# Second attention: group 0 summed, measured and normalised alone, the layernorm scales in three batches, two values spread by TensorE, k ahead of q

### Which function is being tuned?

```python
def _layernorm(x, axis=-1, eps=1e-05):
    m = jnp.mean(x, axis=axis, keepdims=True)
    v = jnp.var(x, axis=axis, keepdims=True)
    return (x - m) / jnp.sqrt(v + eps)
...
            qkv = x @ W_qkv.T
...
            q = (jax.nn.elu(q) + 1.0) * scale
            k = jax.nn.elu(k) + 1.0
...
            def step(carry, inp):
                S, Z = carry
                qi, ki, vi = inp
                attn = jnp.einsum('bhld,bhmd->bhlm', qi, ki) * causal
                num = jnp.einsum('bhlm,bhme->bhle', attn, vi) + jnp.einsum('bhld,bhde->bhle', qi, S)
                den = attn.sum(-1) + jnp.einsum('bhld,bhd->bhl', qi, Z)
                S = S + jnp.einsum('bhmd,bhme->bhde', ki, vi)
                Z = Z + ki.sum(axis=2)
                return ((S, Z), (num, den))
...
    x = x + _L0_ffn_ref(_layernorm(x, axis=-1), ...)
    x = x + _L0_attn_b_ref(_layernorm(x, axis=-1), L0_attn_b_W_qkv, L0_attn_b_W_out)
    x = x + _L0_ffn_ref(_layernorm(x, axis=-1), ...)
```

### Which lines change?

- Group 0 is added by DVE, its statistics, its scales and its normalised tiles are made before anything of another group; POOL adds groups 1 to 7. The second accumulator is loaded into the buffer of the table (tbf), not into the arena.
- The scales come in three batches: group 0 (with ACT's square root), groups 1 to 3, and groups 4 to 7. The last two take an inverse square root from a guess by bit shift and three polishing steps on DVE alone (18 small operations). The statistics of groups 4 to 7 are taken between the first scans of group 0, and their scales after the first scan of group 1.
- TensorE spreads parts 0 and 1 of group 0's v with two more matmuls, ACT copies them to VR; the DMA loads parts 2 to 7 only. The weights for this are laid out by ACT in the mixture before.
- Group 0's k is projected, put through exp and taken ahead of its q. An exp on one column is put early on ACT.

```diff
@@ -171,7 +171,7 @@
         above = sb("above", [P, P], F16)
-        acc1 = arena[:, off[0]:off[0] + NT * D].rearrange("p (t w) -> p t w", w=D)
+        acc1 = tbf[:, 0:NT * D].rearrange("p (t w) -> p t w", w=D)
         G16 = carve(NE * CAP // 2).bitcast(F16).rearrange("p (e s) -> p e s", e=NE)
@@ -225,10 +225,16 @@
         v_stored, qk_cleared = sem("v_stored"), sem("qk_cleared")
+        v_wide, v_spread = sem("v_wide"), sem("v_spread")
+        BY_PE, WIDE_BANK = 2, (1, 7)
         vr_in = [sem(f"vr_in{i}") for i in range(HD)]
...
         BY_POOL = (2, 4, 6, 7)
+
+        def vr_loads(n, i):
+
+            return 16 * (n + 1 - (i < BY_PE))
@@ -388,7 +394,7 @@
-            def replicate(n, values, i):
+            def replicate(values, i):
@@ -397,14 +403,12 @@
                 sp.wait_ge(v_kept, n + 1)
-                if n == 0:
-                    replicate(0, vT[:, 0, :], 0)
                 sp.dma_start(vd[n], vT[:, n % 2, :]).then_inc(v_stored, 16)
                 sp.wait_ge(v_stored, 16 * (n + 1))
-                for i in range(1 if n == 0 else 0, HD):
+                for i in range(BY_PE if n == 0 else 0, HD):
                     if n >= 1:
                         sp.wait_ge(state_ready, (n - 1) * HD + i + 1)
-                    replicate(n, vd[n], i)
+                    replicate(vd[n], i)
             feed(1)
@@ -492,7 +496,7 @@
                 pool.wait_ge(zeroed, 16 * NG)
-                pool.wait_ge(shift_ready, 2 * f + 1)
+                pool.wait_ge(shift_ready, 3 * f + 1)
                 pool.tensor_copy(ident16, ident[:, :]).then_inc(ident16_ready, 1)
@@ -563,7 +567,7 @@
                     return
-                for g in range(1, NG, 2):
+                for g in range(1, NG):
                     t = slice(g * TPG, (g + 1) * TPG)
@@ -573,8 +577,7 @@
                 if n == 0:
-                    pool.wait_ge(x_ready, HALF_NG)
-                    pool.wait_ge(x_ready_pool, HALF_NG)
+                    pool.wait_ge(x_ready_pool, NG - 1)
                     pool.memset(qk, 0.0).then_inc(qk_cleared, 1)
@@ -596,7 +599,7 @@
-                        pool.wait_ge(vr_in[j], 16 * (n + 1))
+                        pool.wait_ge(vr_in[j], vr_loads(n, j))
                         pool.wait_ge(k_even_ready, n + 1)
@@ -617,9 +620,9 @@
-            def root(run):
+            def root(run, tiles=slice(0, NT)):
                 act.wait_ge(vp_ready, run + 1)
-                nc.scalar.activation(s_rt, s_vp, ACT.Sqrt).then_inc(root_ready, 1)
+                nc.scalar.activation(s_rt[:, tiles], s_vp[:, tiles], ACT.Sqrt).then_inc(root_ready, 1)
@@ -730,7 +733,7 @@
                                          ).then_inc(tab_normed, 1)
-                act.wait_ge(shift_ready, 2 * f + 1)
+                act.wait_ge(shift_ready, 3 * f + 1)
                 act.wait_ge(zeroed, 16 * NG)
@@ -753,6 +756,10 @@
                     nc.scalar.activation(WV.rearrange("p (e h) -> p e h", e=HD), wqkv[:, 2, :].rearrange("p (h e) -> p e h", h=NH), ACT.Copy)
+                    for i in range(BY_PE):
+                        e = 2 * (i % 4) + i // 4
+                        nc.scalar.activation(XX[:, i, :].rearrange("p (h a) -> p h a", a=HD),
+                                             wqkv[:, 2, :].rearrange("p (h e) -> p h e", e=HD)[:, :, e:e + 1].to_broadcast([P, NH, HD]), ACT.Copy)
                     nc.scalar.activation(spread_heads.rearrange("p (e h) -> p e h", e=HD),
@@ -770,19 +777,18 @@
             feed(0)
-            root(2)
+            root(2, slice(0, TPG))
+            nc.scalar.activation(nrm[:, 3:4], ident[:, 0:1], ACT.Exp)
+
             def norm(n):
-                if n >= 2:
-                    act.wait_ge(transposed, NG + n - 1)
+                act.wait_ge(shift_ready, 2 if n < NK else 3)
+                act.wait_ge(transposed, NG + n - 1)
                 for t in range(TPG):
...
                 last.then_inc(normed, 1)
-
-            act.wait_ge(shift_ready, 2)
-
@@ -838,19 +844,26 @@
             for n in range(NG + 1):
-                if n < NG:
+                if n == 0:
+                    exp_min(k_prod, 5, exk, k_ready, k_neg, k_exp, n)
+                    exp_min(q_prod, 6, exq, q_ready, q_neg, q_exp, n)
+                elif n < NG:
                     exp_min(q_prod, 6, exq, q_ready, q_neg, q_exp, n)
                     exp_min(k_prod, 5, exk, k_ready, k_neg, k_exp, n)
-                    if n:
-                        keep_v(n)
+                    keep_v(n)
                 else:
                     nc.scalar.activation(nrm[:, 3:4], ident[:, 0:1], ACT.Sqrt)
-                if n + 2 < NG:
+                if n and n + 2 < NG:
                     norm(n + 2)
...
                     keep_k_even(n)
+                if n == 0:
+                    for i in range(BY_PE):
+                        act.wait_ge(v_wide, i + 1)
+                        nc.scalar.activation(VR[:, i, :], ps[:, WIDE_BANK[i], :], ACT.Copy).then_inc(v_spread, 1)
+                    norm(2)
                 if n + 1 < NG:
@@ -1144,8 +1157,6 @@
                 pe.wait_ge(normed, NORMED[2] + m + 1)
-                pe.wait_ge(x_ready, HALF_NG)
-                pe.wait_ge(x_ready_pool, HALF_NG)
                 if m >= 1:
@@ -1170,6 +1181,10 @@
                 nc.tensor.matmul(ps[:, 2, :], WV, xT[:, m * GW:(m + 1) * GW], start=True, stop=True).then_inc(v_prod, 1)
+
+            def spread_values(i):
+
+                nc.tensor.matmul(ps[:, WIDE_BANK[i], :], XX[:, i, :], xT[:, 0:GW], start=True, stop=True).then_inc(v_wide, 1)
@@ -1215,6 +1230,10 @@
                 pe.wait_ge(rs_ready, n + 1)
+                if n == 0:
+                    pe.wait_ge(x_ready, 1)
+                else:
+                    pe.wait_ge(x_ready_pool, n)
                 nc.tensor.matmul(ps[:, 7, :], ident[:, :], xs[:, n * TPG:(n + 1) * TPG, :].rearrange("p t d -> p (t d)"),
@@ -1228,8 +1247,10 @@
             project_v(0)
+            project_k(0)
             project_q(0)
-            project_k(0)
+            for i in range(BY_PE):
+                spread_values(i)
             for n in range(NG + 2):
@@ -1274,23 +1295,38 @@
-            def scales(run, mul, eps):
+            def variances(mul, eps, t):
                 V.settle()
-                V.did(tt(s_d, bst[:, :, 1], bst[:, :, 4], ALU.subtract))
-                V.did(tt(s_w, bst[:, :, 2], bst[:, :, 5], ALU.add))
-                V.step(tt(s_mean, bst[:, :, 1], bst[:, :, 4], ALU.add))
-                V.did(nc.vector.tensor_scalar(s_mean, s_mean, 0.5, None, ALU.mult))
-                V.step(tt(s_d, s_d, s_d, ALU.mult))
-                V.step(nc.vector.scalar_tensor_tensor(s_w, s_d, P / 4.0, s_w, ALU.mult, ALU.add))
-                nc.vector.tensor_scalar(s_vp, s_w, mul / P, eps, ALU.mult, ALU.add).then_inc(vp_ready, 1)
+                V.did(tt(s_d[:, t], bst[:, t, 1], bst[:, t, 4], ALU.subtract))
+                V.did(tt(s_w[:, t], bst[:, t, 2], bst[:, t, 5], ALU.add))
+                V.step(tt(s_mean[:, t], bst[:, t, 1], bst[:, t, 4], ALU.add))
+                V.did(ts(s_mean[:, t], s_mean[:, t], 0.5, None, ALU.mult))
+                V.step(tt(s_d[:, t], s_d[:, t], s_d[:, t], ALU.mult))
+                V.step(stt(s_w[:, t], s_d[:, t], P / 4.0, s_w[:, t], ALU.mult, ALU.add))
+                return ts(s_vp[:, t], s_w[:, t], mul / P, eps, ALU.mult, ALU.add)
+
+            def polish(t):
+
+                V.step(stt(s_q[:, t], s_r[:, t], -0.5, s_r[:, t], ALU.mult, ALU.mult))
+                V.step(tt(s_q[:, t], s_q[:, t], s_vp[:, t], ALU.mult))
+                V.step(stt(s_r[:, t], s_q[:, t], 1.5, s_r[:, t], ALU.add, ALU.mult))
+
+            def scales(run, mul, eps, t=slice(0, NT)):
+
+                variances(mul, eps, t).then_inc(vp_ready, 1)
                 dve.wait_ge(root_ready, run + 1)
-                V.step(nc.vector.reciprocal(s_r, s_rt))
-
-                V.step(tt(s_q, s_r, s_r, ALU.mult))
-                V.step(tt(s_q, s_q, s_vp, ALU.mult))
-                V.step(nc.vector.tensor_scalar(s_q, s_q, -0.5, 1.5, ALU.mult, ALU.add))
-                V.step(tt(s_r, s_r, s_q, ALU.mult))
+                V.step(nc.vector.reciprocal(s_r[:, t], s_rt[:, t]))
+                polish(t)
+
+            def scales_alone(mul, eps, t):
+
+                V.step(variances(mul, eps, t))
+                guess = s_q.bitcast(U32)[:, t]
+                V.step(ts(guess, s_vp.bitcast(U32)[:, t], 1, None, ALU.logical_shift_right))
+                V.step(ts(s_r.bitcast(U32)[:, t], guess, -1.0, float(0x5F3759DF), ALU.mult, ALU.add))
+                for _ in range(3):
+                    polish(t)
@@ -1609,23 +1645,28 @@
                     return
-                for g in range(NG):
-                    t = slice(g * TPG, (g + 1) * TPG)
-                    if g % 2:
-                        dve.wait_ge(x_ready_pool, g // 2 + 1)
-                    else:
-                        dve.wait_ge(x_in[g], ACC_LOADED)
```

(37 more changed lines are left out.)

### Where does the old version spend its time?

One profiled execution on the slowest core, in us unless ns is written; L12 is line 12 of the kernel. 1 busy time (PEld: TensorE's weight loads), 2 busy tenths in 40 slices (PEclk: granted clock), 3 DMA queues, 4 the chain that ended last, 5 costly groups with the idle time before them and its releaser, 6 DMA issues.

```text
span 661.3 us, 8235 instructions
## 1 busy us (share of the span) xinstructions
PE 388.6 (59%) x2258; PEld 274.4 (41%) x2258; DVE 462.2 (70%) x1476; ACT 222.9 (34%) x539; POOL 352.3 (53%) x384
## 2 busy tenths in 40 slices
PE   3887748046332496687006888898943319776630
PEld 3554414034211395567002455555521117765630
DVE  6688999996887653437093989999788885434340
ACT  2576200016662142123005454444267412322200
POOL 6027990002110577888331798988741026887753
PEclk9999788558555599989556587889875558989985
DMA  6790000006013123333834665676160502333321
GB/s 154 302 350 2 0 0 1 0 1 191 1 53 106 41 59 45 47 45 35 195 80 116 171 161 144 169 190 159 40 191 0 159 15 51 50 45 46 45 22 18
DMA packets 57579, 57.84 MB, mean 87 GB/s; under 512 B 6464, under 2 KB 44992, under 8 KB 56256
## 3 DMA queue, kind: packets, MB, share of 16 engines
q1 hardware_dynamic: 42816, 46.79, 24.5%
q0 software_dynamic: 12288, 9.45, 10.4%
q10 hardware_dynamic: 2432, 1.11, 0.7%
HBM read 39.24 MB, written 17.83 MB: 86 GB/s over the span
## 4 chain that ended last, share of the span: by engine, by line
DVE 31%; PE 21%; POOL 16%; issue 14%; DMA 11%; ACT 3%; SPq 1%; DVEq 1%; ACTq 0%; POOLq 0%
DVE arena L1263 12%; POOL acc L544 6%; DMA out<-arena,idx 5%; POOL out L544 4%; DVE arena L1268 3%; DVE tk L1268 3%; POOL tb L606 2%; PE ps L960 2%; PE ps L1129 2%; DVE bst L1275 2%; DMA acc<-arena,idx 2%; POOL arena L531 2%; PE ps L1063 2%; DVE arena L1267 1%; PE ps L1190 1%
## 5 line engine op out<-in xcount | busy, mean ns | idle before, releaser
L531 POOL DMA_INDIRECT arena<-tab,idx x64 | 63.1, 986 | 68.5 <-DVE idx L1267 49.6
L767 ACT ACTIVATE arena<-ps,b 128x256 f32<-128x256 f32 x128 | 50.2, 476 | 134.8 <-PE ps L1129 134.8
L1263 DVE TENSOR_TENSOR arena<-ps,arena 128x256 f32<-128x256 f32 (+1 forms) x74 | 30.9, 427 | 91.9 <-DMA out<-arena,idx 40.9
L1129 PE MATMUL ps<-arena,f1w 128*128 128x256 f32 x256 | 69.9, 422 | 19.4 <-DVE arena L1267 13.8
L606 POOL TENSOR_TENSOR tb<-arena 128x512 f32<-128x512 f32 x64 | 70.5, 1124 | 13.2 <-PE ps L1190 13.1
L1139 PEld LDWEIGHTS ps<-f2w,arena 128*128 128x128 f32 x512 | 64.3, 198 | 4.2 <-issue 2.0
L1139 PE MATMUL ps<-f2w,arena 128*128 128x128 f32 x512 | 64.2, 280 | 1.8 <-DVE arena L1268 1.8
L1129 PEld LDWEIGHTS ps<-arena,f1w 128*128 128x128 f32 x256 | 51.0, 210 | 29.3 <-DVE arena L1267 15.3
L544 POOL DMA_INDIRECT out<-arena,idx x32 | 51.1, 1596 | 22.6 <-DMA out<-arena,idx 12.4
L1263 DVE TENSOR_TENSOR arena<-arena 128x256 f32<-128x256 f32 (+22 forms) x109 | 56.8, 554 | 2.2
L544 POOL DMA_INDIRECT acc<-arena,idx x32 | 50.5, 1580 | 9.8 <-issue 7.9
(11 more groups left out here) (288 smaller groups left out, 999.6 us busy)
## 6 DMA issues: line engine op xcount, KB each, us to landing
arena<-vd SPq DMA_DIRECT2D x63, 256.0 KB, 4.9
tab<-tb SPq DMA_DIRECT2D x8, 640.0 KB, 6.1
f1w<-in_f1T SPq DMA_DIRECT2D x4, 1024.0 KB, 12.0
f2w<-in_f2T SPq DMA_DIRECT2D x4, 1024.0 KB, 13.9
acc<-tb SPq DMA_DIRECT2D x8, 256.0 KB, 19.0
arena<-in_f2b SPq DMA_DIRECT2D x2, 1024.0 KB, 5.7
acc<-xs SPq DMA_DIRECT2D x8, 256.0 KB, 6.1
xs<-acc SPq DMA_DIRECT2D x8, 256.0 KB, 5.5
```

The source lines that it names most:

```text
L531: pool.indirect_dma_start(out=XE[:, e % RX, h, :], out_offset=None, in_=tab[f], in_offset=bass.IndirectOffsetOnAxis(ap=idx[:, i:i + 1], ax ...
L767: last = nc.scalar.activation(hT[:, e % 2, t, :], ps[:, 2 * (e % 2) + t // 2, (t % 2) * CAP:(t % 2 + 1) * CAP], ACT.Gelu, bias=b1[:, e, t: ...
L1129: last = nc.tensor.matmul(ps[:, 2 * (e % 2) + t // 2, (t % 2) * CAP:(t % 2 + 1) * CAP], f1w[:, e, t * P:(t + 1) * P], xeT[:, e % 2, :], st ...
L1263: return nc.vector.tensor_tensor(o, a, b, op)
```

### How fast was the old version?

| | |
|---|---|
| median of 3 runs | 662.01 us (661.01 to 663.97) |
| the profiled execution | 663.17 us, span 661.3 us |
| PE busy | 388.6 us (59%) |
| DVE busy | 462.2 us (70%) |
| ACT busy | 222.9 us (34%) |
| POOL busy | 352.3 us (53%) |
| chain that ended last, by engine | DVE 31%, PE 21%, POOL 16%, issue 14%, DMA 11% |
| DVE bn_stats (L1275), 128x128 | 277 ns each, 128 of them |

### What did the forecast say?

One chain with little overlap, from the second accumulator's landing to POOL's first product, was taken as the bound, with DVE setting the pace from there. The sum 8 - 2 - 1.5, about 4.5 us, gave 657.5 us, range 652.5 to 662.

### What happened to the run time?

New time over old: 0.9933, so faster.

The changed kernel takes 657.31 us (median of 6 runs, 656.17 to 658.47) against 661.88 us for the kernel before on the same chip (6 runs). The ratio is 0.9933, with a 95% interval of 0.9916 to 0.995: 4.6 us, or 0.7%, faster.

A forecast was written before the change was run, and what follows sets the result against it.

The forecast's parts named there:

- The two large terms of the sum: Up to POOL's first product 8 us won; in the attention's first turns 2 and 1.5 us given back on DVE.
- the first term: Start of the attention: POOL's first product moves from 362 to about 354, 8 us earlier.
- Group 0 is ready 9.7 us earlier, less 3 us for POOL beside DVE: Before the attention: normalising starts near 335.6, 9.7 us earlier; eight two-input operations waiting 0.4 us each cost 3 us.
- From the copy of v to POOL's product 11.5 us stay, shorter by 1: Start of the attention: the 11.5 us interval up to part 2 over DRAM stays, shorter by two DMA issues, about 1 us.
- Statistics of two groups cost 2 us in turn 0: DVE after part 2: statistics of two groups still to be taken there cost it 2 us.
- The late scales cost 1.5 us in turn 1, thanks to slack: First turn of group 1: eighteen operations for groups 4 to 7, 3.7 us with the shift, cost 1.5 us given some slack.
- the strongest way to the other side: Late scales: fourteen two-input operations wait about 0.9 us each for POOL, 12.6 us not 1.5, kernel 668.5 us; slower by over 0.5%: 0.09.

### Why was the prediction right, and which of its steps were not?

The time and the direction were right: 657.5 us were forecast and 657.31 measured. The two large terms of the sum also came out, about 8 us of head start (8.8 us by the absolute times of POOL's first product with a part of v, 362.09 to 353.30) less 3.5 us given back (3.4). Inside the first term two steps missed and cancelled, one 2 us too good and one 3.3 us too bad, so it is luck that the time came out within 0.2 us; that group 0 starts earlier, and that part of it is given back in the first two turns, is what was forecast.

The main cause: the way from the landed accumulator to the attention's first scan became 8.4 us shorter (31.2 to 22.8 us from DVE's add of group 0). With group 0 summed, measured and normalised ahead of the rest its normalising starts 5.0 us sooner after that add, and the way from there to the first scan lost 3.4 us more, mostly because the store of v no longer stands behind another copy in its queue. Then 3.4 us are paid back in the first two turns, and everything behind keeps its length (92.0 us to the end of the attention, 179.3 against 179.5 us for the last mixture). That is 5.0 us by the traces and 4.6 us by the medians. Turn 0 is here from the first scan to POOL's denominator product of group 1, turn 1 from there to that of group 2.

TensorE's clock does not explain it: up to the first scan it was granted 0.55 before and 0.59 after, and behind the two turns 0.87 and 0.89, with the same 92.0 us; in turn 0 it was granted 0.50 before and 0.71 after, and turn 0 became longer.

**Group 0 is ready 9.7 us earlier, less 3 us for POOL beside DVE.** Missed by 2 us: DVE's operations between the statistics and the normalising were put at 3.3 us (about fifteen of them, and ACT's square root) and 3 us of waiting, which gave 338.6 us for the normalising; it started at 340.62. They are eleven and the root. With POOL's adds held back they took 2.1 us, with the adds beside them 8.2, so the wait is 6.1 us, twice the forecast. In the trace each waiting operation ends where one of POOL's adds of 1.22 us ends. The forecast let only operations with two SBUF inputs wait; the trace shows 1.19 us for a TENSOR_SCALAR of 4 columns with one input as well, while bn_stats (0.87 us for four) and the reciprocal (0.18 us) did not wait. The Trainium skill, "GPSIMD Engine Reference", section "Specifications", says that the SBUF interfaces are shared with VectorE and that instructions with two SBUF inputs or in a 2-port performance mode contend. By the Trainium skill, "VectorE: DVE Perf Modes", section "Mode 2×_2P — use both read ports for one tensor", an fp32 tensor_scalar from SBUF to SBUF can run in such a mode. The trace agrees, with 1.19 us for both kinds.

**Taking that wait away does not help.** With POOL's adds held until group 0 was normalised, it was normalised 3.7 us after the add instead of 9.8, and the kernel took 659.04 us, a ratio of 0.9951 (0.9925 to 0.9976), no faster than the changed one. The first three of the same small operations for groups 1 to 3 took 2.77 us there instead of 0.36, and they stand ahead of DVE's first operation on k in the attention.

**From the copy of v to POOL's product 11.5 us stay, shorter by 1.** Missed: it became 7.2 us (346.06 to 353.30), 4.3 shorter, and it is another path: before, POOL waited for the load of part 2 (2.21 us), after, the product follows POOL's denominator product at 352.18, which had waited for DVE and not for a DMA. The store of v had stood behind a direct copy of part 0 in the same queue and took 5.0 us to land; without the copy it takes 2.0. The forecast counted only the issue times of two DMAs. The kernel with group 0 alone, and its v and q, k as before the change, stood at a ratio of 1.0013 (0.9993 to 1.0033); with the copy taken away, so that all parts came from DRAM, it took 659.08 us, a ratio of 0.9964 (0.9945 to 0.9983), and its first scan came 23.0 us after the add, against 22.8 in the changed kernel. So, by the medians, it is mostly the free queue that TensorE's two spread parts buy; the matmuls as such were worth 0.2 us at the first scan in these traces. What else lies between 0.9964 and 0.9933 (the intervals overlap) the traces show in turn 1, 19.4 against 17.3 us, where one late operation waited for POOL and TensorE had the lower clock; no run takes these two apart.

**Statistics of two groups cost 2 us in turn 0.** Nearly right in size, not in place: the forecast had part of the statistics ahead of POOL's first product, but all four groups of late statistics, 3.4 us of DVE, came after the first scan. Turn 0 grew by 2.4 us, from 11.9 to 14.3. In the kernel with group 0 alone it went back from 14.3 to 11.8 when they were left out.

**The late scales cost 1.5 us in turn 1, thanks to slack.** Right in kind: turn 1 grew by 1.0 us, from 16.3 to 17.3, though they take 3.5 us of DVE; without them it took 16.6. They ran from 369.69 to 373.2, inside the 3.88 us in which POOL waited for TensorE, and POOL started again at 373.61. So the strongest way to the other side, each of fourteen operations waiting 0.9 us for POOL, did not come true. POOL missed the late operations by 0.4 us only, but more than that stands in its way. In three variants (POOL's adds held back, group 0 alone, and that with all parts from DRAM) POOL started earlier within the turn; it had one product to do and then waited 1.5 to 1.9 us for DVE's next scan, so one late operation took 0.85 us longer and the others nothing. Turn 1 took 18.1 to 19.4 us there.

**Neither half does it alone.** Group 0 alone, with the v and k part undone, took 663.75 us, a ratio of 1.0013: its 5.5 us at the first scan are paid back by 2.4 and 2.0 us of postponed work, and when that work was left out the same kernel took 657.39 us (0.9927). The v and k part alone took 661.57 us (0.9982). So the first explanation held after the result, that group 0's earlier start is nearly the whole gain, fell. At the end of the attention the traces give 0.4 us for the first half and 2.1 to 3.8 us for the second (the smaller by absolute times, the larger counted from the add), of 5.0 for both together; the 0.8 to 2.5 us between lie in how they meet. One microsecond of it is seen: the late scales cost 1.0 us in the full change and 2.0 us with group 0 alone. The scatter between executions is as large as the remainder, so its size stays open. What putting k ahead of q brings was not tried by itself, nor the new buffer of the second accumulator and the early exp, which were in every kernel with group 0 alone.

### What carries over to other kernels?

Work that is taken off a start-up path isn't gone: ask where it lands, and whether that engine has slack there; here a head start of 5.5 us was worth nothing by itself, since the postponed work fell on DVE, which is busy 15.3 of 16 us in the attention's steady stretch. Look at what stands ahead of a transfer in its queue before you count the transfer itself: a copy meant to save time delayed the store behind it by 3 us. A small VectorE operation beside a row of GpSimd tensor operations can take as long as one of these (1.19 against 1.22 us here), so place such operations where GpSimd waits.

### What did the runs show of the hardware?

- DVE operations of 4 columns that take about 0.16 us took up to 1.19 us while POOL ran adds of 1.22 us back to back. Without POOL the same row of operations took 2.1 us, not 8.2.
- A store of 256 KB that landed in 2.0 us took 5.0 us when a copy of the same size had been issued 0.7 us ahead of it.
- The granted clock changed from one stretch of 5 us to the next. In the changed kernel TensorE worked without a gap from 345 to 350 us, which the direct matmuls for v prolonged, and was granted 1.00 (2.4 GHz) from 350 to 355; with all parts from DRAM it had been idle from 345.8 to 348.3 and was granted 0.50 (1.2 GHz) in those 5 us, and a projection of 512 columns took 2.07 us instead of 1.12.

```profile
345.00:350.00 5.00, 5.00 (x8) 2.06 (x7) 4.15 (x20) 2.37 (x4) 0.00 (x0) 0.57 0.14 52
350.00:355.00 5.00, 2.55 (x10) 1.18 (x9) 4.24 (x13) 3.95 (x10) 2.49 (x3) 1.00 1.00 255
```

```profile
345.00:350.00 5.00, 1.92 (x6) 0.71 (x4) 3.97 (x12) 4.17 (x9) 0.51 (x1) 0.81 0.63 185
350.00:355.00 5.00, 4.37 (x6) 2.17 (x7) 4.78 (x17) 1.81 (x4) 3.87 (x5) 0.50 1.06 251
```

The first fence is the changed kernel, the second the one with all parts from DRAM; the columns are the bounds, the length, the busy time of PE, PEld, DVE, ACT and POOL (with the number of instructions), the granted clock, the DMA share and GB/s. In the second the whole stretch began 2.6 us earlier. The faster matmuls did not shorten turn 0 (14.3 against 14.4 us), where DVE is busy for 13.9 and 14.0 us.
